# Attention with signs, then a mixture of experts: signs turned by DMA, counts in wide products, a new order at the seams

## Chip, cores and metric

The kernel runs on one core of a Trainium2 chip. The metric is the time of one execution in device microseconds. The core has five engines with a queue of instructions each: TensorE (PE in the profile; PEld are its weight loads), VectorE (DVE), ScalarE (ACT), GpSimd (POOL) and SyncE (SP, which only issues DMAs here). Each queue runs in its written order; the engines meet at semaphores. A trace of one execution is at hand for the kernel before.

## What is computed

The input is x with 4 batches of 2048 tokens and 256 features. First an attention without softmax, with signs for queries and keys:

```python
Q = sign(x * sign(bv_q)); K = sign(x * sign(bv_k)); V = x * sign(bv_v)
scores = einsum('btd,bsd->bts', Q, K) / 16
attn = where(causal, sigmoid(4 * scores), 0)
x1 = layernorm(x + einsum('bts,bsd->btd', attn, V))
```

Then a mixture of 32 experts of size 256, each token to its best expert, with a capacity of 320 tokens per expert in the order of the tokens:

```python
probs = softmax(x1 @ w_router); top1 = argmax(probs); gate = max(probs)
pos = number of earlier tokens with the same top1;  accepted = pos < 320
y = (silu(rows @ w_gate[e]) * (rows @ w_up[e])) @ w_down[e]
out = layernorm(x1 + where(accepted, gate * y, 0))
```

## The kernel before

The work has an attention part and an expert part, and one program for each engine (`block.sync`, `block.gpsimd`, `block.scalar`, `block.tensor`, `block.vector`) that runs through both.

**Attention.** A batch of 2048 tokens has four query groups g (512 tokens each; G counts them over all batches). A step k is one pair (g, j): group g against 128 keys j, 40 steps per batch: 4, 8, 12 and 16 of them for g = 0 to 3. In a step TensorE makes the scores four steps ahead (`scores`, L746: bf16 products of `k_t` and `q_t`), ScalarE takes the sigmoid twice (`weights`, L593 and L595: once rounded into `hl_ring`, once in full), VectorE takes the difference (`low`, L987), and TensorE adds weights times values in three products per 128 tokens (`values`, L780 to L782: high times high, high times low, low times high, which keeps float32 accuracy).

Queries come from `signs` on ScalarE (L570: signs of 512 tokens into the one buffer `sgn`), `turn_signs` on TensorE (L791: eight 128x128 transposes into PSUM bank M1), `queries` on VectorE (L977: the copy into `q_t`), and `keys` on ScalarE (L584: `q_t` times the sign of the two biases into `k_t`). Values come from `values_signed` (GpSimd), `values_high` (ScalarE), `values_low` (GpSimd).

When a group is summed, side work follows: residual and statistics (VectorE), `rstd` (GpSimd, L389 to L401), `normalise` (ScalarE, L603), `turn_x1` (TensorE, L799), `copy_x1t` (ScalarE), `router` (TensorE, L807), `copy_lgt`, `turn_logits`, `pick` (VectorE: maximum and one-hot rows), `counts` (TensorE: how many earlier tokens chose the same expert), `place` and `gate` (VectorE), and `scatter` (GpSimd, L424), which writes each token's row into its slot of `expert_rows` in DRAM. The tables at L42 to L60 give the step at which each engine does each piece for each group; `AHEAD` means that groups 0 and 1 of a batch are prepared in the batch before it. The order on each engine is thus written out by hand.

SP loads `xall` a batch ahead and stores the normalised rows (`store_alone`) in a fixed order with waits (L286 to L292).

**Passage.** After the last step the last group's side work runs alone, then rows are scattered, SP waits for all scatters (L313) and loads the first experts' rows (`load_xs`). `keep_warm` (L740) lets TensorE repeat a product with no use, in the head and in the passage.

**Experts.** A turn n per expert, four per loop iteration. TensorE: `gate_up(n, 0)`, `turn_x(n + 1)`, `down(n - 1)`, `gate_up(n, 1)`. The rows come as a high part (`high_x`, ScalarE, L691) and a low part (`low_x`, VectorE, L1168); the weights too (`high_weights`, `low_weights`, L1096). `combine` on VectorE ends with the row statistics `zmv` (L1203). GpSimd then runs `second_rstd` (L494 to L500), `numbers` (L484: token numbers of the next rows) and `store` (L509: one scatter of rows to the output for each of three tiles of an expert); between them ScalarE's `second_norm` (L707) writes the rows `o_s`. GpSimd's turn before is:

```python
if n >= 3:
    store(R, n - 3, range(1))
if n >= 2:
    second_rstd(R, n - 2)
numbers(R, n)
if n >= 3:
    store(R, n - 3, range(1, CT))
```

Of the kernel before, what the change touches and what calls it, by code (L numbers as in the profile page):

```python
# [17 lines left out]
ALU = mybir.AluOpType  # L18
# [13 lines left out]
GT = 4  # L32
# [9 lines left out]
SUM = {0: (2, 4), 1: (11, 13), 2: (22, 24), 3: (40, 40)}  # L42
STATS = {3: 1, 0: 6, 1: 14, 2: 25}
NORM = {3: (6, 6, 7, 7), 0: (11, 11, 12, 12), 1: (23, 23, 24, 24), 2: (30, 31, 31, 32)}
TURN = {3: 6, 0: 11, 1: 21, 2: 29}
COPY = {3: 9, 0: 16, 1: 25, 2: 32}
ROUTE = {3: 7, 0: 15, 1: 24, 2: 30}
LCOPY = {3: 10, 0: 19, 1: 26, 2: 34}
LTURN = {3: 7, 0: 16, 1: 26, 2: 32}
PICK = {3: 9, 0: 18, 1: 28, 2: 34}  # L50
COUNT = {3: 9, 0: 19, 1: 28, 2: 35}
EXPS = {3: 11, 0: 20, 1: 31, 2: 39}
PLACE = {3: 10, 0: 21, 1: 31, 2: 39}
GATE = {3: (16, 16), 0: (21, 22), 1: (32, 33), 2: (38, 39)}
AHEAD = (0, 1)
SIGN = {2: 5, 3: 18, 0: 23, 1: 35}
PREP = {2: 4, 3: 16, 0: 24, 1: 33}
QUERY = {2: 6, 3: 20, 0: 30, 1: 39}
KEY = {1: (2, 2), 2: (12, 16), 3: (27, 32), 0: (38, 39)}
VHIGH = {2: 14, 3: 25, 0: 33, 1: 39}  # L60


def bass_postln_attn_moe_kernel(nc, x, bv_q, bv_k, bv_v, w_router, w_gate, w_up, w_down, out):
# [25 lines left out]
    with ExitStack() as ctx:  # L89
# [25 lines left out]
        sgn = sb("sgn", [P, GT, D], BF16)  # L115
        q_t = sb("q_t", [P, DC, T], BF16)
# [47 lines left out]
        small_in = sem("small_in")  # L164
# [5 lines left out]
        bsgn_ready = sem("bsgn_ready")  # L170
        qksgn_ready = sem("qksgn_ready")
# [5 lines left out]
        qt_ready = sem("qt_ready")  # L177
        kt_ready = sem("kt_ready")
# [12 lines left out]
        x1t_ready = sem("x1t_ready")  # L191
        lgt_done = sem("lgt_done")
# [69 lines left out]
        def _(sp):  # L262
# [5 lines left out]
            for n, v in enumerate((bv_q, bv_k)):  # L268
                sp.dma_start(bvec[:, n, :], v.rearrange("(c p) -> p c", p=P),
                             allow_slow_non_contiguous=True).then_inc(small_in, 16)  # L270
            sp.dma_start(bv_row[:, :], bv_v.partition_broadcast(P)).then_inc(small_in, 16)
            sp.dma_start(w_r[:, :, :], w_router.rearrange("(c p) e -> p c e", p=P)).then_inc(small_in, 16)
            for q in range(1, NG):
                load_x(0, q)
# [62 lines left out]
        def _(pool):  # L337
# [126 lines left out]
            pool.wait_ge(bsgn_ready, 2)  # L464
# [90 lines left out]
        def _(act):  # L555
# [5 lines left out]
            act.wait_ge(small_in, 64)  # L561
            s_.activation(bsgn[:, :, :], bvec[:, :, :], ACT.Sign).then_inc(bsgn_ready, 1)
            s_.activation(bv_row[:, :], bv_row[:, :], ACT.Sign).then_inc(bsgn_ready, 1)
            act.wait_ge(bsgn_ready, 2)

            def signs(b, q):
                act.wait_ge(x_in[q], (b + 1) * 16)

                atleast(act, sgn_turned, b * NG + q)
                s_.activation(sgn[:, :, :], xall[:, bass.ds(b * (T // P) + GT * q, GT), :], ACT.Sign)\  # L570
                    .then_inc(sgn_ready, 1)
# [8 lines left out]
            def keys(b, q, c):  # L580

                n = b * NG + q
                act.wait_ge(qt_ready, n + 1)
                s_.activation(k_t[:, c, q * GQ:(q + 1) * GQ], q_t[:, c, q * GQ:(q + 1) * GQ], ACT.Copy,  # L584
                              scale=qk_sgn[:, c:c + 1]).then_inc(kt_ready, 1)
# [82 lines left out]
            signs(0, 0)  # L668
            signs(0, 1)
            act.wait_ge(qksgn_ready, 1)  # L670
            for c in range(DC):
                keys(0, 0, c)
            values_high(0, 0)
# [63 lines left out]
        def _(pe):  # L737
            mm = nc.tensor.matmul

            def keep_warm(n, bank=0, moving=q_t[:, 0, 0:GQ]):  # L740
# [5 lines left out]
            def scores(b, k):  # L746
# [3 lines left out]
                if j == 0:  # L750
                    pe.wait_ge(qt_ready, b * NG + g + 1)
# [5 lines left out]
                for c in range(DC):  # L757
                    last = mm(o, k_t[:, c, j * P:(j + 1) * P], q_t[:, c, g * GQ + lo:(g + 1) * GQ],  # L758
# [26 lines left out]
            def turn_signs(b, q):  # L785
# [3 lines left out]
                for c in range(DC):  # L789
                    for i in range(GT):  # L790
                        last = nc.tensor.transpose(o[:, c, i * P:(i + 1) * P], sgn[:, i, c * P:(c + 1) * P],  # L791
# [11 lines left out]
            def router(G):  # L803
                pe.wait_ge(x1t_ready, DC * (G + 1))
                for c in range(DC):
                    for i in range(GT):
# [8 lines left out]
            def counts(G):  # L815
# [4 lines left out]
                for i in range(GT):  # L820
                    o = ps[:, M0, i * E:(i + 1) * E]
                    mm(o, tri[:, :], rows[:, i, :], start=True, stop=False)
                    for h in range(i):
                        mm(o, onesb[:, :], rows[:, h, :], start=False, stop=False)
                    last = mm(o, onesb[:, :], rows[:, GT, :], start=False, stop=True)
                last.then_inc(counts_done, 1)

            def batch(b, first, last):
                for k in range(NS):
# [5 lines left out]
                    for g in (3, 0, 1, 2):  # L835
# [3 lines left out]
                        if k == TURN[g]:  # L839


                            prepared = b * NG + 2 + sum(PREP[q] < k for q in (2, 3, 0, 1))
                            if last:
                                prepared = min(prepared, B * NG)
# [9 lines left out]
                    for q in range(NG):  # L854
                        if k == PREP[q] and not (q in AHEAD and last):
                            bb = b + 1 if q in AHEAD else b


                            atleast(pe, qt_ready, bb * NG + q)
                            turn_signs(bb, q)  # L860
# [5 lines left out]
            pe.wait_ge(qt_ready, 1)  # L866
            turn_signs(0, 1)
            keep_warm(6, moving=identb[:, :])
            for k in range(SB):
                scores(0, k)  # L870
            keep_warm(2, bank=M0)
# [6 lines left out]
            keep_warm(20)  # L878
# [28 lines left out]
            def gate_up(R, n, f):  # L907
                e, p = R * U + n, n % 2
                if f == 0:
                    pe.wait_ge(wl_ready, e + 1)  # L910
                    pe.wait_ge(xh_ready, e + 1)
                    pe.wait_ge(xl_ready, e + 1)
                atleast(pe, h_ready, FC * (e - 1) + f + 1)
                for u in range(2):
                    o = ps[:, 2 + 2 * f + u, 0:CAP]
                    for c in range(DC):
# [3 lines left out]
                        mm(o, wh, x_l[:, p, c, :], start=False, stop=False)  # L920
                        last = mm(o, wl, x_h[:, p, c, :], start=False, stop=(c == DC - 1))  # L921
# [29 lines left out]
            keep_warm(8, bank=M0)  # L951
# [12 lines left out]
        def _(dve):  # L964
# [7 lines left out]
            def queries(b, q):  # L972
# [4 lines left out]
                v_.tensor_copy(q_t[:, :, q * GQ:(q + 1) * GQ], o).then_inc(qt_ready, 1)  # L977
# [126 lines left out]
            def batch(b, first, last):  # L1104
                for k in range(NS):
# [20 lines left out]
                    for q in range(NG):  # L1126
                        if k == QUERY[q] and not (q in AHEAD and last):
                            queries(b + 1 if q in AHEAD else b, q)

            queries(0, 0)  # L1130
            queries(0, 1)

# [11 lines left out]
            low_weights(0, 0)  # L1144
# [7 lines left out]
            v_.tensor_copy(x1_t[:, 1, :], ps[:, M0 + 1, :]).then_inc(x1t_ready, 1)  # L1152
            low_weights(0, 1)
# [8 lines left out]
            dve.wait_ge(zmv_clear, 1)  # L1162

# [88 lines left out]
```

## Time and profile before

| | us |
|---|---|
| median of three runs | 599.86 (599.64 to 600.53) |
| the profiled execution | 600.7 |
| its span, first to last instruction | 599.0 |
| TensorE busy | 555.3 |
| TensorE weight loads busy | 478.3 |
| VectorE busy | 398.8 |
| ScalarE busy | 383.2 |
| GpSimd busy | 386.5 |

Busy means the union of an engine's instructions. Matmuls overlap one another, so their mean durations are longer than the distance from one start to the next; the starts show what one costs in the queue. The attention lasts to about 320 us of the span, the passage to about 349, the experts to about 577.

### The profile page before, as it was taken

Reading aid. Unit: us, or ns where it says so; the run is one execution under the profiler, and the core shown is the slowest. Engines: PE = TensorE matmul, PEld = TensorE weight load, DVE = VectorE, ACT = ScalarE, POOL = GpSimd, SP = SyncE. Lnnn points to the kernel's source line nnn. Section 1 sums busy time; section 2 is a strip of 40 time slices with the busy share of each in tenths; the row PEclk is TensorE's granted clock in tenths of the full one; section 3 lists DMA queues with packets and bytes.
Section 4 is the critical chain, followed back from the end, with each engine's and each line's share of the span. In section 5 each row is a group of like instructions: output and inputs, shape, how many; then the busy total and the mean of one; then the engine's idle time right before and its main releaser. Section 6 shows DMA issues by size and latency. Waiting matters only on the chain. (4 is left out here: it accounts for less than half of the span.)

```text
span 599.0 us, 13890 instructions
## 1 busy us (share of the span) xinstructions
PE 555.3 (93%) x4197; PEld 478.3 (80%) x4236; DVE 398.8 (67%) x1015; ACT 383.2 (64%) x755; POOL 386.5 (65%) x579
## 2 busy tenths in 40 slices
PE   5999999999999999999998989999999999999940
PEld 4889888898988989889896378888888888888830
DVE  1646778758686676966766337777777777777730
ACT  4897778978779788697782125555555555565530
POOL 3562777778766777768763604766666766677772
PEclk9999999999999999999999799999999999999995
DMA  8991131233302332063110135666666666666300
GB/s 266 367 328 45 68 108 37 71 107 107 107 33 72 102 106 100 26 202 112 66 51 6 54 110 165 181 186 175 205 174 191 189 203 182 189 180 193 112 21 24
DMA packets 68207, 78.16 MB, mean 130 GB/s; under 512 B 7934, under 2 KB 59374, under 8 KB 68160
## 3 DMA queue, kind: packets, MB, share of 16 engines
q1 hardware_dynamic: 60992, 63.26, 34.8%
q0 software_dynamic: 7168, 14.30, 6.6%
q8 instruction: 26, 0.43, 0.3%
q14 instruction: 21, 0.17, 0.1%
HBM read 44.29 MB, written 37.90 MB: 137 GB/s over the span
## 5 line engine op out<-in xcount | busy, mean ns | idle before, releaser
L780 PE MATMUL ps<-v_hl,hl_ring 128*128 128x256 f32 x544 | 176.0, 324 | 0.0
L781 PE MATMUL ps<-v_hl,hl_ring 128*128 128x256 f32 x544 | 153.3, 282 | 0.0
L782 PE MATMUL ps<-v_hl,hl_ring 128*128 128x256 f32 x544 | 153.1, 281 | 0.0
L509 POOL DMA_INDIRECT out_dram<-alone,ids x96 | 98.4, 1025 | 54.9 <-ACT alone L707 34.1
L780 PEld LDWEIGHTS ps<-v_hl,hl_ring 128*128 128x128 f32 x544 | 103.3, 190 | 15.3 <-issue 1.4
L987 DVE TENSOR_TENSOR hl_ring<-ps,hl_ring 128x512 fp32r<-128x512 f32 (+3 forms) x160 | 93.2, 601 | 18.9 <-ACT ps L595 13.5
L781 PEld LDWEIGHTS ps<-v_hl,hl_ring 128*128 128x128 f32 x544 | 103.5, 190 | 2.4
L782 PEld LDWEIGHTS ps<-v_hl,hl_ring 128*128 128x128 f32 x544 | 103.1, 190 | 0.0
L593 ACT ACTIVATE hl_ring<-ps 128x512 fp32r<-128x512 f32 (+3 forms) x160 | 85.6, 535 | 15.7 <-PE ps L761 13.8
L424 POOL DMA_INDIRECT expert_rows<-xrow,slot x64 | 64.5, 1008 | 45.9 <-issue 32.3
L934 PE MATMUL ps<-xall,a_buf 128*128 128x256 f32 (+1 forms) x384 | 92.9, 384 | 1.0 <-DVE a_buf L1176 1.0
L595 ACT ACTIVATE ps<-ps 128x512 f32<-128x512 f32 (+3 forms) x160 | 86.7, 542 | 0.0
L698 ACT ACTIVATE a_buf<-ps 128x320 f32<-128x320 f32 x64 | 28.0, 437 | 91.7 <-PE ps L921 91.7
L758 PE MATMUL ps<-q_t,k_t 128*128 128x512 bf16 (+3 forms) x284 | 78.1, 348 | 6.9 <-DVE hl_ring L987 3.3
L919 PE MATMUL ps<-hl_ring,v_hl 128*128 128x320 f32 x256 | 82.5, 322 | 0.2
L921 PE MATMUL ps<-hl_ring,v_hl 128*128 128x320 f32 x256 | 79.0, 309 | 0.0
L920 PE MATMUL ps<-hl_ring,v_hl 128*128 128x320 f32 x256 | 79.0, 309 | 0.0
L934 PEld LDWEIGHTS ps<-xall,a_buf 128*128 128x128 f32 (+1 forms) x384 | 61.1, 172 | 21.9 <-issue 10.6
L1176 DVE TENSOR_TENSOR a_buf<-a_buf,ps 128x320 f32<-128x320 f32 x64 | 31.2, 487 | 47.8 <-ACT a_buf L698 46.5
L919 PEld LDWEIGHTS ps<-hl_ring,v_hl 128*128 128x128 f32 x256 | 48.0, 188 | 12.8 <-issue 12.8
L707 ACT ACTIVATE alone<-z,zrs 128x256 f32<-128x256 f32 (+1 forms) x96 | 50.4, 590 | 11.2 <-POOL zrs L500 10.8
L920 PEld LDWEIGHTS ps<-hl_ring,v_hl 128*128 128x128 f32 x256 | 48.1, 188 | 0.0
(124 smaller groups left out, 1007.4 us busy)
## 6 DMA issues: line engine op xcount, KB each, us to landing
expert_rows<-xs SPq DMA_DIRECT2D x40, 258.0 KB, 6.0
xs<-expert_rows SPq DMA_DIRECT2D x32, 258.0 KB, 3.0
xall<-in_L_attn_x_dram SPq DMA_DIRECT2D x16, 512.0 KB, 4.5
out_dram<-alone SPq DMA_DIRECT2D x16, 512.0 KB, 3.3
xall<-in_L_ffn_w_gate_dram SPq DMA_DIRECT2D x32, 256.0 KB, 3.8
xall<-in_L_ffn_w_up_dram SPq DMA_DIRECT2D x32, 256.0 KB, 4.0
xall<-in_L_ffn_w_down_dram SPq DMA_DIRECT2D x32, 256.0 KB, 4.6
xs<-expert_rows SPq DMA_DIRECT2D x32, 64.5 KB, 3.1
```

Of the source, the lines that this page charges most:

```text
L509: g_.indirect_dma_start(out=out_rows, out_offset=bass.IndirectOffsetOnAxis(ap=ids[0:rows, n % U, t:t + 1], axis=0), in_=o_s[0:rows, p, t, ...
L593: s_.activation(hl_ring[:, 0, k % WRING, lo:GQ], ps[:, k % SB, lo:GQ], ACT.Sigmoid, scale=0.25)\
L595: s_.activation(ps[:, k % SB, lo:GQ], ps[:, k % SB, lo:GQ], ACT.Sigmoid, scale=0.25)\
L758: last = mm(o, k_t[:, c, j * P:(j + 1) * P], q_t[:, c, g * GQ + lo:(g + 1) * GQ], start=(c == 0), stop=(c == DC - 1 and not diag))
L780: mm(o, ah, v_hl[:, 0, j, :], start=(j == 0 and i % 2 == 0), stop=False, skip_group_check=True)
L781: mm(o, ah, v_hl[:, 1, j, :], start=False, stop=False, skip_group_check=True)
L782: last = mm(o, al, v_hl[:, 0, j, :], start=False, stop=(j == GT * g + i), skip_group_check=True)
L919: mm(o, wh, x_h[:, p, c, :], start=(c == 0), stop=False)
L920: mm(o, wh, x_l[:, p, c, :], start=False, stop=False)
L921: last = mm(o, wl, x_h[:, p, c, :], start=False, stop=(c == DC - 1))
L934: last = mm(o, act_h[:, p, f, t * P:t * P + m], raw[:, s, 4 + f, :], start=(f == 0), stop=(f == FC - 1))
L987: v_.tensor_tensor(hl_ring[:, 1, r, lo:GQ], ps[:, k % SB, lo:GQ], hl_ring[:, 0, r, lo:GQ].bitcast(F32), ALU.subtract).then_inc(al_ready, 1)
```

## The change

- **Signs.** In the first batch, the signs are turned as before, by TensorE. In batches 1 to 3 SP turns them with one transposing DMA per group, from `sgn` (now laid out by feature half first) into `q_t` (now by group). `turn_signs` and `queries` for these groups go from TensorE and VectorE; waits on `qt_ready` become waits on the DMA's semaphore `qt_in`. ScalarE overwrites `sgn` only after the DMA is through. SP's order of loads, stores and turns is written anew.
- **Counts.** Five wide products in place of fourteen with 32 columns.
- **Head.** Each of the small loads has its own semaphore. VectorE makes one half of the first keys and the first high values; the first scores come ahead of the second group's turn.
- **Passage.** `low_weights` of the first two experts move behind the last scatter; `router` waits for each half of its input; fewer warm-up products (20 to 15, 8 to 4).
- **Experts and tail.** `gate_up(n, 0)` has the products with the low rows last, behind a wait of their own. GpSimd's turn has a new order, in the loop and after it.
- **Side work.** Most entries of the step tables move by a step or a few.

```diff
-SIGN = {2: 5, 3: 18, 0: 23, 1: 35}
-PREP = {2: 4, 3: 16, 0: 24, 1: 33}
+SIGN = {2: 0, 3: 18, 0: 23, 1: 37}
+PREP = {2: 4, 3: 18, 0: 26, 1: 31}
-KEY = {1: (2, 2), 2: (12, 16), 3: (27, 32), 0: (38, 39)}
-VHIGH = {2: 14, 3: 25, 0: 33, 1: 39}
+KEY = {1: (2, 2), 2: (10, 17), 3: (27, 34), 0: (38, 39)}
+VHIGH = {2: 13, 3: 24, 0: 35, 1: 39}
...
+            def turn_signs(b, q):
+
+                sp.wait_ge(sgn_ready, b * NG + q + 1)
+                sp.wait_ge(scores_ready, (b - 1) * NS + min(NS, OFF[3] + GT * q + GT))
+                sp.dma_start(q_t[:, q, :, :].rearrange("p c (i t) -> p (c i) t", t=P),
+                             sgn[:, :, :, :].rearrange("p c i d -> p (c i d)"), transpose=True).then_inc(qt_in, 16)
...
             for b in range(1, B):
-                for q in range(NG):
-
-                    sp.wait_ge(v_ready, (b - 1) * NG + q + 1)
-                    sp.wait_ge(sgn_ready, (b - 1) * NG + q + 1)
-                    load_x(b, q)
-                    store_alone((b - 1) * NG + q, q % 2)
+                G = (b - 1) * NG
+                if b > 1:
+                    turn_signs(b - 1, 2)
+                    store_alone(G - 1, (NG - 1) % 2)
+                next_x(b, 0)
+                store_alone(G, 0)
+                next_x(b, 1)
+                if b > 1:
+                    turn_signs(b - 1, 3)
+                next_x(b, 2)
+                store_alone(G + 1, 1)
+                turn_signs(b, 0)
+                next_x(b, 3)
+                store_alone(G + 2, 0)
+                turn_signs(b, 1)
+            turn_signs(B - 1, 2)
+            store_alone((B - 1) * NG - 1, (NG - 1) % 2)
+            turn_signs(B - 1, 3)
...
-                if n >= 3:
-                    store(R, n - 3, range(1))
                 if n >= 2:
                     second_rstd(R, n - 2)
+                if n >= 3:
+                    store(R, n - 3, range(CT - 1, CT))
                 numbers(R, n)
-                if n >= 3:
-                    store(R, n - 3, range(1, CT))
+                if n >= 2:
+                    store(R, n - 2, range(CT - 1))
...
             turn(RL, 3)
-            store(RL, 1, range(1))
             second_rstd(RL, 2)
-            store(RL, 1, range(1, CT))
-            store(RL, 2, range(1))
+            store(RL, 1, range(CT - 1, CT))
+            store(RL, 2, range(CT - 1))
             second_rstd(RL, 3)
-            store(RL, 2, range(1, CT))
+            store(RL, 2, range(CT - 1, CT))
             store(RL, 3)
...
-            act.wait_ge(small_in, 64)
+            act.wait_ge(bvec_in, 32)
             s_.activation(bsgn[:, :, :], bvec[:, :, :], ACT.Sign).then_inc(bsgn_ready, 1)
...
+                if b > 0:
+                    atleast(act, qt_in, 16 * ((b - 1) * NG + q))
+                atleast(act, sgn_turned, min(b * NG + q, NG))
...
             def router(G):
-                pe.wait_ge(x1t_ready, DC * (G + 1))
...
                 for c in range(DC):
+                    if G == B * NG - 1 and c == 1:
+                        pe.wait_ge(x1t_late, 1)
+                    else:
+                        pe.wait_ge(x1t_ready, DC * G + c + 1)
...
-                for i in range(GT):
-                    o = ps[:, M0, i * E:(i + 1) * E]
-                    mm(o, tri[:, :], rows[:, i, :], start=True, stop=False)
-                    for h in range(i):
-                        mm(o, onesb[:, :], rows[:, h, :], start=False, stop=False)
-                    last = mm(o, onesb[:, :], rows[:, GT, :], start=False, stop=True)
-                last.then_inc(counts_done, 1)
+                mm(logits, tri[:, :], rows[:, 0:GT, :], start=True, stop=False, skip_group_check=True)
+                for h in range(GT - 1):
+                    mm(logits[:, h + 1:GT, :], onesb[:, :],
+                       rows[:, h, :].unsqueeze(1).broadcast_to([P, GT - 1 - h, E]), start=False, stop=False,
+                       skip_group_check=True)
+                mm(logits, onesb[:, :], rows[:, GT, :].unsqueeze(1).broadcast_to([P, GT, E]), start=False, stop=True,
+                   skip_group_check=True).then_inc(counts_done, 1)
...
-            keep_warm(20)
+            keep_warm(15)
...
                         mm(o, wh, x_h[:, p, c, :], start=(c == 0), stop=False)
-                        mm(o, wh, x_l[:, p, c, :], start=False, stop=False)
-                        last = mm(o, wl, x_h[:, p, c, :], start=False, stop=(c == DC - 1))
+                        mm(o, wl, x_h[:, p, c, :], start=False, stop=False)
+                if f == 0:
+                    pe.wait_ge(xl_ready, e + 1)
+                for u in range(2):
+                    o = ps[:, 2 + 2 * f + u, 0:CAP]
+                    for c in range(DC):
+                        wh = w_h[:, p, 2 * u + c, f * P:(f + 1) * P]
+                        last = mm(o, wh, x_l[:, p, c, :], start=False, stop=(c == DC - 1))
...
-            keep_warm(8, bank=M0)
+            keep_warm(4, bank=M0)
...
             queries(0, 0)
+            dve.wait_ge(qt_ready, 1)
+            v_.tensor_scalar(k_t[:, 1, 0:GQ], q_t[:, 0, 1, :], qk_sgn[:, 1:2], None, ALU.mult).then_inc(kt_ready, 1)
+            dve.wait_ge(vs_ready, 1)
+            v_.tensor_copy(v_hl[:, 0, 0:GT, :], v_f32).then_inc(vh_ready, 1)
             queries(0, 1)
...
             statistics(G, 1)
-            low_weights(0, 0)
...
-            v_.tensor_copy(x1_t[:, 1, :], ps[:, M0 + 1, :]).then_inc(x1t_ready, 1)
-            low_weights(0, 1)
+            v_.tensor_copy(x1_t[:, 1, :], ps[:, M0 + 1, :]).then_inc(x1t_late, 1)
...
+            dve.wait_ge(scattered[1], 16 * GT * B * NG // 2)
+            low_weights(0, 0)
+            low_weights(0, 1)
```

## Rows read from the trace of the kernel before

**Rows 1.** Busy time by stretch (us): stretch, length, engines, granted clock, DMA.

```profile
166.32:243.85 77.53, 75.22 (x685) 67.54 (x693) 56.35 (x149) 62.62 (x133) 57.13 (x68) 1.00 0.25 80
348.80:577.10 228.30, 227.14 (x1338) 193.51 (x1338) 167.47 (x407) 124.53 (x217) 145.98 (x272) 1.00 0.57 168
```

**Rows 2.** Timeline of TensorE's weight loads, batch 0: start, us, instruction, count.

```profile
23.88 0.45 PEld L791 LDWEIGHTS ps<-identb,sgn 128*128 128x128 bf16 x8
24.29 0.15 PEld L758 LDWEIGHTS ps<-q_t,k_t 128*128 128x128 bf16 x2
```

**Rows 3.** Timeline of TensorE around one group's counts, last batch.

```profile
316.56 0.19 PE L822 MATMUL ps<-hot,tri 128*128 128x32 bf16 x1
...
316.92 0.37 PE L780 MATMUL ps<-v_hl,hl_ring 128*128 128x256 f32 x1
```

**Rows 4.** DMA issues of the page: count, KB each, median us to landing.

```profile
expert_rows<-xs SPq DMA_DIRECT2D x40, 258.0 KB, 6.0
xs<-expert_rows SPq DMA_DIRECT2D x32, 258.0 KB, 3.0
xall<-in_L_attn_x_dram SPq DMA_DIRECT2D x16, 512.0 KB, 4.5
```

**Rows 5.** Timeline of ScalarE, batches 1 and 2.

```profile
158.66 0.55 ACT L595 ACTIVATE ps<-ps 128x384 f32<-128x384 f32 x1
...
197.57 1.08 ACT L570 ACTIVATE sgn<-xall 128x1024 bf16<-128x1024 f32 x1
```

**Rows 6.** Timeline of TensorE's weight loads, batch 2.

```profile
168.59 0.13 PEld L758 LDWEIGHTS ps<-q_t,k_t 128*128 128x128 bf16 x2 [0.39 <-issue]
...
208.16 0.12 PEld L758 LDWEIGHTS ps<-q_t,k_t 128*128 128x128 bf16 x2
```

**Rows 7.** Timeline of the head, three engines; in brackets idle before, and releaser.

```profile
1.88 0.46 SPq L269 DMA_DIRECT2D bvec<-in_L_attn_bv_k_dram  x1
...
7.86 0.20 ACT L562 ACTIVATE bsgn<-bvec 128x4 f32<-128x4 f32 x1 [3.87 <-DMA w_r<-in_L_ffn_w_router_dram]
...
13.90 1.23 DVE L1134 TENSOR_TENSOR v_hl<-z,v_hl 128x1024 fp32r<-128x1024 f32 x1 [0.32 <-ACT v_hl L578]
```

**Rows 8.** DMA issues in the first 8 us: count, KB each, us to landing.

```profile
bvec<-in_L_attn_bv_k_dram SPq DMA_DIRECT2D x1, 1.0 KB, 2.9
```

**Rows 9.** Timeline of the passage, three engines.

```profile
323.37 1.09 POOL L389 TENSOR_SCALAR small<-mv 128x4 f32<-128x4 f32 x1 [8.75 <-DVE mv L1009]
...
347.84 0.82 DVE L1168 TENSOR_TENSOR hl_ring<-ps,hl_ring 128x640 fp32r<-128x640 f32 x1 [11.51 <-ACT hl_ring L691]
...
348.78 0.19 PEld L919 LDWEIGHTS ps<-hl_ring,v_hl 128*128 128x128 f32 x1 [0.55 <-issue]
```

**Rows 10.** Groups by line, GpSimd: count, busy us, mean ns, idle before.

```profile
L389 POOL TENSOR_SCALAR small<-mv 128x4 f32<-128x4 f32 x16 | 4.8, 298 | 13.1 <-DVE mv L1009 12.7
```

**Rows 11.** Timeline of GpSimd in the expert loop.

```profile
368.41 0.24 POOL L494 TENSOR_SCALAR zrs<-zmv 128x3 f32<-128x3 f32 x1 [1.62 <-DVE zmv L1203]
...
482.03 0.24 POOL L494 TENSOR_SCALAR zrs<-zmv 128x3 f32<-128x3 f32 x1 [0.31 <-DVE zmv L1203]
...
483.62 0.20 POOL L500 TENSOR_TENSOR zrs<-zrs 128x3 f32<-128x3 f32 x1
483.92 0.31 POOL L484 COPY ids<-xs 128x2 uint32<-128x2 uint32 x2
485.33 1.12 POOL L509 DMA_INDIRECT out_dram<-alone,ids  x1 [1.10 <-ACT alone L707]
...
487.98 0.98 POOL L509 DMA_INDIRECT out_dram<-alone,ids  x1 [0.30 <-issue]
```

**Rows 12.** Timeline of the tail, GpSimd and VectorE.

```profile
577.14 1.11 POOL L509 DMA_INDIRECT out_dram<-alone,ids  x1 [0.60 <-issue]
...
578.41 0.29 DVE L1203 BATCH_NORM_AGGREGATE zmv<-zst 128x2 f32<-128x6 f32 x3
...
588.25 0.91 POOL L509 DMA_INDIRECT out_dram<-alone,ids  x1 [0.30 <-issue]
```

More of the change, by code:

```diff
@@ L163, in bass_postln_attn_moe_kernel @@
         x_in = [sem(f"x_in{q}") for q in range(NG)]
-        small_in = sem("small_in")
+        bvec_in = sem("bvec_in")
+        bv_row_in = sem("bv_row_in")
+        w_r_in = sem("w_r_in")
         zero_step = sem("zero_step")
@@ L269, in _ @@
                 sp.dma_start(bvec[:, n, :], v.rearrange("(c p) -> p c", p=P),
[L270 to L273, printed above, removed]
+                             allow_slow_non_contiguous=True).then_inc(bvec_in, 16)
+            sp.dma_start(bv_row[:, :], bv_v.partition_broadcast(P)).then_inc(bv_row_in, 16)
+            load_x(0, 1)
+            sp.dma_start(w_r[:, :, :], w_router.rearrange("(c p) e -> p c e", p=P)).then_inc(w_r_in, 16)
+            for q in range(2, NG):
                 load_x(0, q)
@@ L668, in _ @@
             signs(0, 0)
+            act.wait_ge(bv_row_in, 16)
+            s_.activation(bv_row[:, :], bv_row[:, :], ACT.Sign).then_inc(bv_row_ready, 1)
+            act.wait_ge(qksgn_ready, 1)
+            keys(0, 0, 0)
             signs(0, 1)
[L670 to L673, printed above, removed]
             batch(0, True, False)
@@ L750, in scores @@
                 if j == 0:
-                    pe.wait_ge(qt_ready, b * NG + g + 1)
+                    if b == 0:
+                        pe.wait_ge(qt_ready, g + 1)
+                    else:
+                        pe.wait_ge(qt_in, 16 * ((b - 1) * NG + g + 1))
                 if j == GT * g:
@@ L757, in scores @@
                 for c in range(DC):
-                    last = mm(o, k_t[:, c, j * P:(j + 1) * P], q_t[:, c, g * GQ + lo:(g + 1) * GQ],
+                    last = mm(o, k_t[:, c, j * P:(j + 1) * P], q_t[:, g, c, lo:GQ],
                               start=(c == 0), stop=(c == DC - 1 and not diag))
@@ L790, in turn_signs @@
                     for i in range(GT):
-                        last = nc.tensor.transpose(o[:, c, i * P:(i + 1) * P], sgn[:, i, c * P:(c + 1) * P],
+                        last = nc.tensor.transpose(o[:, c, i * P:(i + 1) * P], sgn[:, c, i, :],
                                                    identb[:, :])
@@ L839, in batch @@
                         if k == TURN[g]:
-                            prepared = b * NG + 2 + sum(PREP[q] < k for q in (2, 3, 0, 1))
-                            if last:
-                                prepared = min(prepared, B * NG)
+                            prepared = NG if b > 0 else 2 + sum(PREP[q] < k for q in (2, 3))
                             atleast(pe, slot_ready, G)
@@ L854, in batch @@
                     for q in range(NG):
[L855 to L860, printed above, removed]
+                        if first and k == PREP[q] and q not in AHEAD:
+                            pe.wait_ge(qt_ready, q)
+                            turn_signs(0, q)
             pe.wait_ge(consts, 10)
@@ L1126, in batch @@
                     for q in range(NG):
-                        if k == QUERY[q] and not (q in AHEAD and last):
-                            queries(b + 1 if q in AHEAD else b, q)
+                        if first and k == QUERY[q] and q not in AHEAD:
+                            queries(0, q)
             queries(0, 0)
+            dve.wait_ge(qt_ready, 1)
+            v_.tensor_scalar(k_t[:, 1, 0:GQ], q_t[:, 0, 1, :], qk_sgn[:, 1:2], None, ALU.mult).then_inc(kt_ready, 1)
+            dve.wait_ge(vs_ready, 1)
+            v_.tensor_copy(v_hl[:, 0, 0:GT, :], v_f32).then_inc(vh_ready, 1)
             queries(0, 1)
```

66 lines of the change are left out of this document (37 added, 29 removed).

## Prediction

> **What bounds the kernel now.** I read the busy times by stage first. In a steady batch of the attention TensorE is busy 75.22 of 77.53 us, with the granted clock at 1.00, while VectorE has 56, ScalarE 63 and GpSimd 57 us of work; in the expert stage it is busy 227.14 of 228.30 us [rows 1]. So in these two stages the time is TensorE's queue: work taken off that queue counts in full, work taken off another engine counts only where TensorE was seen to wait. Three stretches remain where TensorE has no work of its own, and there a chain of single instructions sets the time: the head (to about 16 us), the passage between attention and experts, and the tail after the last down projection. I read those as timelines, engine by engine, and the DMA issues for the price of transfers.
>
> **Signs turned by DMA.** Twelve groups (batches 1 to 3) lose eight TensorE transposes each. One group holds the engine from 23.88 to 24.29 us, 0.41 us [rows 2], so 12 x 0.41 = 4.9 us leave TensorE's queue. The twelve VectorE copies that emptied PSUM go too; VectorE is not the limit, so I count nothing for them. In their place SP issues twelve transposing DMAs of 256 KB, SBUF to SBUF. The trace has none. The nearest transfers of that size land 3.0 us after issue (a load of 258 KB) and 6.0 us (a store of 258 KB through a full queue); between them stands the 512 KB load with 4.5 us [rows 4]. I take 4.5 us, as a transfer in a mostly idle queue, and keep 3.0 and 6.0.
>
> Is there room for it? The tight group is q = 1. ScalarE would make its signs after step 37, whose second sigmoid ends at 159.21 us in batch 1; with 1.08 us of signs and, by my estimate, 0.5 us for the two gate activations ahead of them it is done at 160.8 us. TensorE needs the result for the scores that it starts at 168.59 us [rows 5, 6]. That is 7.8 us. For q = 3 the signs end at 198.65 us and the scores start at 208.16 us, 9.5 us [rows 5, 6]; q = 2 and q = 0 have more than 12. All three prices fit, so the transfer costs nothing in the forecast; its cover is the three to five steps of scores and values between. If it came late, three queues would stop: ScalarE, whose next signs (step 0) wait for the old ones to be read, with all later sigmoids behind them; TensorE at its scores; and SP, with a store and a load behind the transpose. SP's own new waits stand behind stores of finished rows, which are ready before the signs are, so they add none.
>
> **Counts.** Fourteen 32-column products hold TensorE from 316.56 to 316.92 us, 0.36 us [rows 3]. Five wide ones stream 128 + 96 + 64 + 32 + 128 = 448 columns. A 128-column bf16 instruction took 0.41 / 8 = 0.051 us [rows 2], so 3.5 x 0.051 = 0.18 us. Fifteen groups inside the attention give 15 x 0.18 = 2.7 us. The sixteenth lies in the passage and waits for VectorE; nothing.
>
> **Side work placed anew.** TensorE's idle time in a batch is 2.3 us [rows 1], so the new steps can win or lose about that much per batch at the bounds. I take zero.
>
> Attention: 4.9 + 2.7 = 7.6 us gained.
>
> **Head.** The second bias load is issued at 1.88 us and lands 2.9 us after issue [rows 7, 8], before 5 us, but ScalarE starts on them at 7.86 us, since its wait also covers the router weights [rows 7]. With a wait of their own the chain starts up to 2.9 us earlier. VectorE gets more to do before its first residual of weights, among it a copy of 1,024 columns for the high values; the elementwise operation of that size took 1.23 us [rows 7]. Bounds: 2.9 us if this hides, 2.9 - 1.2 = 1.7 us if it stands in the chain. The first product cannot start before that residual, so I take 1.7.
>
> **Passage.** Two pieces count. VectorE's low weights no longer run beside the first GpSimd operation of the variance chain, which took 1.09 us where the mean of its sixteen is 0.30 [rows 9, 10]: 0.8 us. The first gate product started at 348.78 us, behind the 0.82 us low part and eight warm-up matmuls; now it can start when the low part does, at 347.84 us [rows 9]: 0.9 us. Sum 1.7 us. The router now waits for each half of its input by itself; the part of one copy that this may save I leave out. The shorter warm-ups (20 to 15, 8 to 4) stand beside other engines' work and cost nothing unless the clock falls; the low weights now come after the last scatter, beside a load of rows. In the steady expert stage the split of the low products moves nothing: the same 24 products, and the low part is ready early.
>
> **Experts and tail.** Here the order of GpSimd's queue changes in every turn, and this is the part that I weigh most. Before, a turn ran: variance chain, row numbers, three scatters. The chain starts at 482.03 us and its last operation ends at 483.82; the copies of numbers start at 483.92, the first scatter at 485.33 us, and the third ends at 488.96: 6.93 us of work [rows 11]. TensorE's pace, from 368.41 to 482.03 us over sixteen turns, is 7.10 us [rows 11]. So GpSimd had 0.17 us to spare per turn. The new order is chain, one scatter, numbers, two scatters. A scatter right behind the chain waits 0.60 us, as the tail shows, where the old order had 0.10 us of gap; the first scatter of a burst takes 1.12 us, and behind the numbers the 1.10 us gap stays [rows 11, 12]. The new turn: 1.8 (chain) + 0.60 + 1.12 + 0.31 (numbers) + 1.10 + 1.12 + 0.30 + 0.98 = 7.33 us, more than TensorE's 7.10. GpSimd becomes the pace. Bounds for the gap behind the chain: 0.30 us, as between two scatters, which gives 7.03 and no loss; 1.10 us, as behind the numbers, which gives 7.83. The tail's 0.60 lies between the same two instructions, so I take it.
>
> The end under 7.33: the second chain starts at 368.41 us; 29 turns later, 368.41 + 29 x 7.33 = 581.0, starts that of expert 30; without numbers the next needs 1.8 + 0.60 + 1.12 + 2 x 1.28 = 6.1 us, so expert 31 starts at 587.1; its chain, one scatter of expert 30 and three of its own are 1.8 + 0.60 + 1.12 + 3 x 1.28 = 7.4 us: 594.5. The last scatter now ends at 588.25 + 0.91 = 589.2 us [rows 12]. Experts and tail lose 5.3 us.
>
> **Sum.** -7.6 - 1.7 - 1.7 + 5.3 = -5.7 us. The profiled execution took 600.7 us (span 599.0 and 1.7 around it), 0.84 above the median of 599.86. So 595.0 on its own scale, 594.2 as a median. A difference under 0.2% (1.2 us) can't be told from none here.
>
> **Rival 1: the tail is truly shorter.** If the gap behind the chain is hidden, GpSimd keeps TensorE's pace. Then expert 31's chain starts when its statistics end, 578.41 + 0.29 = 578.7 us, and the last scatter ends 7.4 us later at 586.1, 3.1 us before the old end [rows 12]. For it: the sum of 7.33 is only 0.23 above 7.10. Against: the 0.60 stands in the row. Time: 599.86 - 11.0 - 3.1 = 585.8.
>
> **Rival 2, slower: the transposing DMA is late.** With a landing of T us after the signs, TensorE loses T - 7.8 at q = 1 and T - 9.5 at q = 3, three times each. At T = 9.6 this is (1.8 + 0.1) x 3 = 5.7 us and the forecast gain is gone; at 10.9 it is (3.1 + 1.4) x 3 = 13.5 us and the time 608. For it: no row shows such a transfer, and eight blocks one after another may not go at a copy's rate. Against: the three rows end at 6.0 us. The Trainium skill, VectorE: DVE Perf Modes, section "The three transpose paths", gives 1309 ns for a 128x128 bf16 block through the DMA, which for eight blocks in series is an estimate of 10.5 us and would make this rival come true. Its page DMA: Bandwidth & Descriptors, section "Latency and other measured facts", gives an effective 261 GB/s instead, by estimate 1 us of streaming, which would not. No run before this one shows which holds.
>
> **Rival 3: a longer gap.** With 0.85 us behind the chain (the loop computes semaphore values in registers, which the tail does not), a turn is 7.58 us, 29 x 0.25 = 7.3 us more: 601.5.
>
> **How the numbers follow.** Forecast (589 to 599) 0.46; rival 1 (583 to 588) 0.25; rival 2 (597 and up) 0.15; rival 3 (599 to 608) 0.09; others 0.05. The range 583 to 602 leaves out most of rival 2 and the far end of rival 3, some 0.2. Faster: 0.45 + 0.25 + 0.04 = 0.74; within 0.2%: 0.06; slower: 0.20.
>
> **What would show it.** Steady batches about 2 us shorter, with signs and counts as above; the first GpSimd operation of the passage at 0.3 us; GpSimd's chains in the loop 7.3 us apart without waiting for statistics, and TensorE with gaps there. Wrong: chains 7.1 us apart (rival 1), scores waiting for a transposing DMA (rival 2).

## The result, and the profile after

| | before | after |
|---|---|---|
| median, us | 599.64 (15 runs) | 602.12 (15 runs) |
| ratio | | 1.0048, 95% interval 1.0034 to 1.0061 |
| profiled execution, span | 600.7, 599.0 | 603.33, 601.6 |

The changed kernel is half a per cent slower. The time lies 0.1 us above the range that was given, and on the other side of zero than the forecast. To see where it went, I cut both profiled executions at the same four places: the first and the last product of weights and values, the first gate product, and the end of the last scatter to the output. These are TensorE's rows of before (start, us, instruction):

```profile
16.76 0.47 PE L780 MATMUL ps<-v_hl,hl_ring 128*128 128x256 f32 x1
...
320.49 0.28 PE L782 MATMUL ps<-v_hl,hl_ring 128*128 128x256 f32 x1
...
348.81 0.39 PE L919 MATMUL ps<-hl_ring,v_hl 128*128 128x320 f32 x1
```

and the same of after, with GpSimd's last scatter (that of before is in [rows 12]):

```profile
17.30 0.47 PE L817 MATMUL ps<-v_hl,hl_ring 128*128 128x256 f32 x1
...
314.91 0.28 PE L819 MATMUL ps<-v_hl,hl_ring 128*128 128x256 f32 x1
...
340.25 0.38 PE L953 MATMUL ps<-hl_ring,v_hl 128*128 128x320 f32 x1
...
590.88 0.91 POOL L539 DMA_INDIRECT out_dram<-alone,ids  x1 [0.30 <-issue]
```

| stage, us | before | after | moved by | predicted |
|---|---|---|---|---|
| head, to the first product of values | 16.76 | 17.30 | +0.5 | -1.7 |
| attention | 303.73 | 297.61 | -6.1 | -7.6 |
| passage | 28.32 | 25.34 | -3.0 | -1.7 |
| experts and tail | 240.35 | 251.54 | +11.2 | +5.3 |
| sum | 589.16 | 591.79 | +2.6 | -5.7 |

Three stages came within 2.3 us of their terms; the fourth lost twice what was reckoned. Of the 8.3 us between the predicted and the measured sum the experts and tail hold 5.9, the head 2.2 and the attention 1.5; the passage gave 1.3 back.

**Experts.** Busy time by stretch (columns as in [rows 1]): a steady batch, then the first gate product to the last chain.

```profile
164.62:239.37 74.75, 73.05 (x616) 64.96 (x624) 52.99 (x144) 62.74 (x133) 57.20 (x69) 1.00 0.35 97
340.22:584.70 244.48, 232.63 (x1339) 194.16 (x1338) 169.29 (x414) 119.55 (x218) 158.56 (x278) 0.99 0.52 160
```

The batch of 77.53 us now takes 74.75, with 2.17 us less on TensorE. In the experts TensorE was busy for all but 1.2 us up to the end of its work in [rows 1]. Now it stands idle for 11.9 us of the stretch: 5.9 of them lie in gaps between its products, the rest behind its last product, which ends at 578.76 us. Its busy time grew too, by 5.5 us for as many products; the views don't show why. On the page of after, 5.1 us of the gaps are waits for VectorE's `a_buf`, and VectorE waits 63.0 us (46.5 before) for ScalarE's. The view of waits shows whom ScalarE waits for (us in total, times, longest), before and then after:

```profile
ACT alone L707 <- POOL zrs L500: 10.8, 10, 4.3
```

```profile
ACT alone L741 <- POOL zrs L530: 106.9, 30, 5.3
...
POOL zrs L524 <- DVE zmv L1247: 11.7, 2, 11.4
```

ScalarE's `second_norm` waits for GpSimd's chain in 30 turns of 32, ten times as long as before, and GpSimd itself waits for VectorE's statistics only at the first two. GpSimd is the pace. One of its turns in the loop, with the starts of its neighbours:

```profile
480.95 0.52 POOL L524 TENSOR_SCALAR zrs<-zmv 128x3 f32<-128x3 f32 x1
...
488.52 0.37 POOL L524 TENSOR_SCALAR zrs<-zmv 128x3 f32<-128x3 f32 x1
488.87 0.18 POOL L525 TENSOR_TENSOR zrs<-zmv,mone 128x3 f32<-128x3 f32 x1
489.20 0.89 POOL L527 TENSOR_TENSOR zrs<-zrs,mhalf 128x3 f32<-128x3 f32 x1
490.23 0.20 POOL L530 TENSOR_TENSOR zrs<-zrs 128x3 f32<-128x3 f32 x1
491.14 1.03 POOL L539 DMA_INDIRECT out_dram<-alone,ids  x1 [0.71 <-ACT alone L741]
492.17 0.32 POOL L514 COPY ids<-xs 128x2 uint32<-128x2 uint32 x2
493.57 1.01 POOL L539 DMA_INDIRECT out_dram<-alone,ids  x1 [1.08 <-issue]
494.89 0.97 POOL L539 DMA_INDIRECT out_dram<-alone,ids  x1 [0.31 <-issue]
495.89 0.51 POOL L524 TENSOR_SCALAR zrs<-zmv 128x3 f32<-128x3 f32 x1
```

Two gaps are open in front of scatters, 0.71 us behind the chain and 1.08 behind the numbers, where [rows 11] show one; the turn is 7.37 us. The one ahead of it, whose first operation takes 0.52 us and not 0.37, has 7.57. A few are longer still, among them the one that starts at 495.89:

```profile
359.50 0.24 POOL L524 TENSOR_SCALAR zrs<-zmv 128x3 f32<-128x3 f32 x1 [0.33 <-DVE zmv L1247]
...
413.79 0.43 POOL L524 TENSOR_SCALAR zrs<-zmv 128x3 f32<-128x3 f32 x1
...
504.60 0.27 POOL L524 TENSOR_SCALAR zrs<-zmv 128x3 f32<-128x3 f32 x1
...
578.80 0.28 POOL L524 TENSOR_SCALAR zrs<-zmv 128x3 f32<-128x3 f32 x1
```

From 413.79 to 495.89 us, eleven turns, the mean is 7.46; over all 29 from 359.50 to 578.80 it is 7.56, since four took 8.07 to 8.71 us (the last of these from 495.89 to 504.60).

What the stretched operations have in common stands on VectorE, which subtracts the low weights (L1136) once a turn. Two of the meetings, VectorE and GpSimd:

```profile
398.30 1.22 DVE L1136 TENSOR_TENSOR v_hl<-xall,v_hl 128x1024 fp32r<-128x1024 f32 x1
398.34 1.92 POOL L527 TENSOR_TENSOR zrs<-zrs,mhalf 128x3 f32<-128x3 f32 x1
...
495.08 1.22 DVE L1136 TENSOR_TENSOR v_hl<-xall,v_hl 128x1024 fp32r<-128x1024 f32 x1
```

The operation that takes 0.89 us in the turn above takes 1.92 beside the subtraction. The first operation of the chain at 495.89, which takes 0.24 us at 359.50, takes 0.51 and ends 0.10 us after the subtraction; in 21 turns it ends 0.08 to 0.10 us after it. In each of the four long turns the subtraction falls on a longer piece: a copy, a scatter, the operation at 398.34, and the last gap and scatter before 504.60. The kernel before has one such turn, of 8.33 us from 503.33:

```profile
511.66 0.26 POOL L494 TENSOR_SCALAR zrs<-zmv 128x3 f32<-128x3 f32 x1
```

There the first scatter starts only at 508.02, 0.18 us behind a subtraction; in the turns from 371.70 us to there it had started within 0.14 us of one. TensorE shows no gap by it: it is busy for all of the 60 us from 500 to 560.

### The profile page after: what moved, and what is told of

Read it like the earlier page. It is cut to its first block and busy times, and to the rows that moved or that the text cites. A ratio compares the mean times of both kernels' runs of the same rounds, so it can differ in the third digit from the quotient of the medians.

```text
span 601.6 us, 13371 instructions
## 1 busy us (share of the span) xinstructions
PE 553.4 (92%) x3947; PEld 470.1 (78%) x3985; DVE 393.5 (65%) x1005; ACT 376.5 (63%) x753; POOL 393.9 (65%) x579
## 5 line engine op out<-in xcount | busy, mean ns | idle before, releaser
L974 PE MATMUL ps<-xall,a_buf 128*128 128x256 f32 (+1 forms) x384 | 95.0, 389 | 5.9 <-DVE a_buf L1220 5.1
L627 ACT ACTIVATE hl_ring<-ps 128x512 fp32r<-128x512 f32 (+3 forms) x160 | 85.7, 535 | 17.4 <-PE ps L798 15.0
L953 PE MATMUL ps<-hl_ring,v_hl 128*128 128x320 f32 x256 | 79.4, 322 | 0.0
L954 PE MATMUL ps<-hl_ring,v_hl 128*128 128x320 f32 x256 | 76.0, 309 | 0.0
L961 PE MATMUL ps<-hl_ring,v_hl 128*128 128x320 f32 x256 | 47.9, 309 | 0.0
L407 POOL TENSOR_TENSOR v_hl<-z,v_hl 128x1024 fp32r<-128x1024 f32 x15 | 36.0, 2401 | 14.7 <-ACT v_hl L609 14.6
```

The source lines that it names most:

```text
L627: s_.activation(hl_ring[:, 0, k % WRING, lo:GQ], ps[:, k % SB, lo:GQ], ACT.Sigmoid, scale=0.25)\
L953: mm(o, wh, x_h[:, p, c, :], start=(c == 0), stop=False)
L954: mm(o, wl, x_h[:, p, c, :], start=False, stop=False)
L974: last = mm(o, act_h[:, p, f, t * P:t * P + m], raw[:, s, 4 + f, :], start=(f == 0), stop=(f == FC - 1))
```

## The experiments

Ratios are to the kernel before, run on the same chip; 1.0048 is the changed kernel's.

### GpSimd's order

`old_turn`: the changed kernel, GpSimd's turn (written short here) and tail as before.

```diff
-    second_rstd(n - 2); store(n - 3, last tile); numbers(n); store(n - 2, tiles 0, 1)
+    store(n - 3, tile 0); second_rstd(n - 2); numbers(n); store(n - 3, tiles 1, 2)
```

> The changed kernel with GpSimd's turn and tail in the order of the kernel before; all else stays changed. Theory 1 (the new order is the whole loss: its turn of 7.56 us in the mean is longer than TensorE's 7.10, and the stretch from the first gate product to the end of the last scatter grew from 240.4 to 251.6 us): that stretch falls back to about 240.4 us, the time to 602.1 - 11.2 = 590.9. Theory 2 (the split of the low products, the late low weights or the earlier start of the experts cost it): the stretch stays near 251 us, the time near 602.

590.47 us, ratio 0.9853 (0.9829 to 0.9876). The stage falls from 251.5 to 240.0 us. Theory 1. So the rest of the change is worth 9.5 us.

`new_turn_alone`: the kernel before with the reverse of this edit alone.

> The kernel before with nothing but GpSimd's new turn and tail. Theory 1: from the first gate product at 348.8 us the stretch takes 251.6 instead of 240.4 us, the time is 599.9 + 11.2 = 611. Theory 2: the order by itself costs little, 600, and is better by up to 3 us for its shorter tail.

610.44 us, 1.0166 (1.0148 to 1.0185). Theory 1 again: the order by itself costs some 11 us, in either kernel. The long turns come again in the same four places (8.05, 8.18, 8.25 and 8.71 us), so they aren't chance. What is dear about it, the split of the burst or the rows that it waits for (the gap of 0.71 us is put down to ScalarE's rows)? `split_burst` keeps the split, but scatters only rows that are one turn older (its tail, not shown here, is that of the kernel before):

```diff
-    second_rstd(n - 2); store(n - 3, last tile); numbers(n); store(n - 2, tiles 0, 1)
+    second_rstd(n - 2); store(n - 3, tile 0); numbers(n); store(n - 3, tiles 1, 2)
```

> The changed kernel with GpSimd's turn as chain, first scatter, numbers, two scatters, but all three scatters of the same expert, one turn older, whose rows ScalarE has long written; tail in the old order. Theory A (the split of the burst costs, as each burst pays an open gap in front of its first scatter): turn 7.4 to 7.6 us as in the changed kernel, and the tail up to 3.1 us longer: 602 to 605. Theory B (in the changed kernel the scatters wait for rows that ScalarE writes only behind the chain): the wait is gone, TensorE sets the pace, 591.

612.16 us, 1.0214 (1.0190 to 1.0237). One turn of it:

```profile
477.57 0.20 POOL L530 TENSOR_TENSOR zrs<-zrs 128x3 f32<-128x3 f32 x1
478.53 1.12 POOL L539 DMA_INDIRECT out_dram<-alone,ids  x1 [0.76 <-ACT alone L742]
479.66 0.32 POOL L514 COPY ids<-xs 128x2 uint32<-128x2 uint32 x2
481.01 0.98 POOL L539 DMA_INDIRECT out_dram<-alone,ids  x1 [1.03 <-POOLq L517]
482.30 0.93 POOL L539 DMA_INDIRECT out_dram<-alone,ids  x1 [0.30 <-issue]
483.23 0.51 POOL L524 TENSOR_SCALAR zrs<-zmv 128x3 f32<-128x3 f32 x1
```

The gaps are the same, 0.76 and 1.03 us, with rows written long before: theory A. The releaser named in the first gap is only the last semaphore that the profile saw. Its time was missed by 7 us: besides turns of 7.4 to 7.5 us it has more long ones, of 8.6 and more, in which the subtraction falls on a scatter. ScalarE also waits six times, 20.1 us in all, for scatters of the older rows to leave its output buffer, which it doesn't in the changed kernel.

`numbers_first` puts the burst together again by one move:

```diff
+    numbers(n)
     second_rstd(n - 2)
     store(n - 3, last tile)
-    numbers(n)
     store(n - 2, tiles 0, 1)
```

> The changed kernel with one move: the row numbers stand ahead of the variance chain, so that the three scatters of a turn are one burst again. Theory A (a burst of scatters pays one open gap in front of it, 0.71 us, and the split into one and two pays two, 0.71 and 1.08): turn 0.32 + 0.1 to 0.5 + 1.9 + 0.71 + 1.03 + 0.30 + 1.01 + 0.30 + 0.97 = 6.6 to 7.0 us, below TensorE's 7.10; TensorE sets the pace again and the tail is 3.1 us shorter than in the kernel before: 602.1 - 11.2 - 3.1 = 587.8. Theory B (the 1.08 us belong to the numbers, wherever they stand): turn about 7.6 us as now, time 602.

586.32 us, 0.9770 (0.9747 to 0.9793): faster than both kernels. Its turn:

```profile
485.37 0.32 POOL L514 COPY ids<-xs 128x2 uint32<-128x2 uint32 x2
486.01 0.24 POOL L524 TENSOR_SCALAR zrs<-zmv 128x3 f32<-128x3 f32 x1 [0.32 <-issue]
...
487.60 0.20 POOL L530 TENSOR_TENSOR zrs<-zrs 128x3 f32<-128x3 f32 x1
488.51 1.38 POOL L539 DMA_INDIRECT out_dram<-alone,ids  x1 [0.71 <-ACT alone L741]
490.19 1.00 POOL L539 DMA_INDIRECT out_dram<-alone,ids  x1 [0.30 <-issue]
491.49 0.99 POOL L539 DMA_INDIRECT out_dram<-alone,ids  x1 [0.30 <-DMA out_dram<-alone,ids]
```

Behind the numbers 0.32 us are left of the 1.08, so theory A. The subtraction now falls on the first scatter, which takes 1.38 us. Chains are 7.10 us apart (25 turns from 372.40 to 549.92 us), and TensorE has no gap (busy time by stretch):

```profile
344.00:560.00 216.00, 216.00 (x1273) 183.95 (x1272) 162.89 (x396) 123.04 (x210) 151.65 (x265) 1.00 0.60 175
```

`old_turn_new_tail` asks whether the tail or the loop made the 4.2 us between `numbers_first` and `old_turn`:

```diff
-    store(1, tile 0); chain(2); store(1, tiles 1, 2); store(2, tile 0); chain(3); store(2, tiles 1, 2); store(3)
+    store(1, tiles 0, 1); chain(2); store(1, tile 2); store(2, tiles 0, 1); chain(3); store(2, tile 2); store(3)
```

> The changed kernel with GpSimd's turn of the kernel before in the loop and, behind the loop, one scatter fewer left for the end (two, chain, one, two, chain, one, three). Theory 1 (numbers_first gained its 4.2 us over old_turn by its loop, which moves two scatters of each expert a turn earlier so that GpSimd arrives at the tail with less to do): the tail by itself only puts off the two last chains, as GpSimd already comes to them late: 589 to 591. Theory 2 (the order of the tail is what gained): 587.

589.81 us, 0.9854 (0.9830 to 0.9878), as `old_turn`: the order of the tail by itself gains nothing, so theory 2 is out. That the short tail needs the two scatters that the loop takes a turn earlier is argued, not shown. And not all of the 4.2 us lie here: the two profiled executions differ by 3.0 us, of which the stage has 1.6 (240.0 and 238.5) and the head 1.5.

### Attention

`narrow_counts`: the fourteen products of 32 columns in the changed kernel.

```diff
-                mm(logits, tri[:, :], rows[:, 0:GT, :], ...)
+                for i in range(GT):
+                    mm(o, tri[:, :], rows[:, i, :], start=True, stop=False)
...
```

> The changed kernel with the fourteen narrow products per count. Theory 1 (TensorE's queue sets the attention): its 15 counts there cost 5.17 us of distance from start to start instead of 2.59, the time rises by 2.6 to 604.7. Theory 2 (they stand where TensorE waits anyway): 602.1.

602.62 us, 1.0058 (1.0039 to 1.0076): 0.6 us more than the changed kernel, within the error of both. Its attention took 298.42 us, that of the ten other profiles with wide counts and free keys 296.86 to 298.01, mean 297.40. So by this one profile the wide counts are worth about 1.0 us (0.4 to 1.6). What is left, 303.73 - 298.42 = 5.3, belongs to the signs and the moved side work together; no run tells these two apart. Neither theory as it stood: TensorE's queue is 2.6 us shorter, but only about 1.0 us of that reaches the time. TensorE's idle time is 4.1 us in this attention and 4.9 to 7.9 in four with wide counts (after, `changed_again`, `numbers_first`, `old_turn`).

`keys_behind_signs` makes the transposing DMA visible. In batches 1 to 3 ScalarE's keys of group 2 stand directly behind its signs.

```diff
                         if k == SIGN[q]:
                             signs(bb, q)
+                            if q == 2 and b > 0:
+                                for c in range(DC):
+                                    keys(b, q, c)
```

> The changed kernel with ScalarE's keys of group 2, in batches 1 to 3, put directly behind its signs of that group, so that ScalarE waits in the open for the transposing DMA. Theory 1 (the transfer lands some 4.5 us after the signs, as the prediction took it, between 3.0 and 6.0): three waits of ScalarE of 3 to 6 us, the time up to 3 x 5 = 15 us longer, 605 to 617. Rival (eight blocks one after another, 1.3 us each): three waits of about 10 us, 620 to 632.

One execution, 621.27 us. ScalarE's timeline, and below it the view of its waits (us in total, times, longest):

```profile
89.34 1.04 ACT L599 ACTIVATE sgn<-xall 128x1024 bf16<-128x1024 f32 x1
94.29 1.33 ACT L618 ACTIVATE k_t<-q_t,qk_sgn 128x512 bf16<-128x512 bf16 x2 [3.91 <-DMA q_t<-sgn]
```

```profile
ACT k_t L618 <- DMA q_t<-sgn: 12.1, 3, 4.6
```

Three waits of 4.0 us in the mean and 4.6 at most: the transfer is what theory 1 says. The total fits the rival's, and only the waits tell them apart: of the 19 us over the changed kernel 12 are ScalarE's own, and behind the first wait TensorE's granted clock was down to 0.72 from 95 to 101 us as well. What the other 7 us are made of is not told apart further.

### Head

`changed_again` is the changed kernel, profiled once more.

> The changed kernel unchanged, for a second profile of its head. Theory H (the head of the first profile came late by chance: VectorE's half of the first keys started 0.14 us behind GpSimd's first product of values and took 2.35 us beside it, where it takes 0.35 alone): with the key half ahead of GpSimd the first product of values starts at 14.0 us, otherwise at 15.5 to 17.3. Rival: it is always 2.35 us, 17.3.

One execution, 601.4 us. The timelines of the first profile, then of this one:

```profile
8.34 2.34 POOL L400 TENSOR_TENSOR z<-xall,bv_row 128x1024 f32<-128x1024 f32 x1 [4.59 <-ACT bv_row L704]
8.48 2.35 DVE L1172 TENSOR_SCALAR k_t<-q_t,qk_sgn 128x512 bf16<-128x512 bf16 x1
```

```profile
8.38 0.35 DVE L1172 TENSOR_SCALAR k_t<-q_t,qk_sgn 128x512 bf16<-128x512 bf16 x1
8.50 2.44 POOL L400 TENSOR_TENSOR z<-xall,bv_row 128x1024 f32<-128x1024 f32 x1 [4.76 <-ACT bv_row L704]
...
14.38 0.47 PE L817 MATMUL ps<-v_hl,hl_ring 128*128 128x256 f32 x1
```

Theory H: the first product of values at 14.38 instead of 17.30 us. The head has two courses, told apart by 0.1 us in who comes first. Of the eleven profiles of the changed kernel and its variants in which nothing held GpSimd back, five had the key half (VectorE's half of the first keys) first (0.35 us, first product 14.0 to 15.0) and six had it behind GpSimd's product (1.8 to 2.4 us, first product 14.6 to 17.4).

`low_values_first` makes the low part of the first values ahead of the copy of the second group.

```diff
-            queries(0, 1)
             dve.wait_ge(vh_ready, 1)
             v_.tensor_tensor(v_hl[:, 1, 0:GT, :], v_f32, ...)
+            queries(0, 1)
```

> The changed kernel with one move in the head: VectorE makes the low part of the first values ahead of its copy of the second group's signs, which waits 3.05 us for a turn that now stands behind four scores on TensorE. Theory 1 (that wait is why the first product of values came 0.55 us later than before although the first scores came 2.7 us earlier): the first residual of weights starts at 15.2 us instead of 16.2, the time falls by 1.0 to 601.1. Theory 2 (the residual waits for the sigmoids or the gain is swallowed by the experts): 602.1.

600.34 us, 1.0007 (0.9993 to 1.0020): 2.5 us less than the changed kernel, and the intervals don't meet. But its profile fell on the early course, with a first product at 14.32 us, where the changed kernel has 14.38 on that course; so the profile doesn't show what the edit did. `numbers_and_low_values_first` has this edit and that of `numbers_first`.

> The two edits that helped by themselves, together: row numbers ahead of the chain, and in the head the low part of the first values ahead of the second group's copy. If they add up: 586.3 - 1.8 = 584.5. If the second one's gain was the chance of the head's state in those executions: 586.3.

587.18 us, 0.9786 (0.9759 to 0.9813), no better than `numbers_first`. Its key half came late (1.82 us), and the first product still started at 14.56 us, where the other five on that course had 15.5 to 17.4: there the edit helps the head. What it is worth in the whole stays open, as one pair shows 2.5 us and the other none. `numbers_first_keys_alone` is `numbers_first` with one more edit, that GpSimd waits for the key half:

```diff
             pool.wait_ge(bv_row_ready, 1)
+            pool.wait_ge(k0_ready, 1)
             values_signed(0, 0)
```

> The kernel with the row numbers ahead of the chain, and GpSimd's first product of values held back until VectorE has made its half of the first keys. Theory H: the key half takes 0.35 us in every execution, the first product of values starts at 14.0 to 14.5 us, the time is 585.5 to 586.5 and its spread of 3.2 us shrinks to about 1.5. Rival (the values, now later, stand in the chain): 0.5 us more than without the wait, 586.8.

586.81 us, 0.9786 (0.9758 to 0.9814). The key half took 0.35 us, but neither time nor spread (583.88 to 588.95) improved; the rest of theory H fails. In that execution the granted clock was 0.65 from 17 to 20 us, so the key half isn't all that varies.

### Passage

`low_weights_in_passage`: the two subtractions back at their old places.

```diff
             statistics(G, 1)
+            low_weights(0, 0)
...
             v_.tensor_copy(x1_t[:, 1, :], ps[:, M0 + 1, :]).then_inc(x1t_late, 1)
+            low_weights(0, 1)
...
-            low_weights(0, 0)
-            low_weights(0, 1)
```

> The changed kernel with VectorE's low weights of the first two experts back in the passage, beside GpSimd's variance chain and behind the second copy of the turned rows. Theory 1 (beside VectorE's subtraction GpSimd's first operation of the chain takes 1.09 us instead of 0.21, and the chain sets the passage): 0.9 us more, 603.0. Rival (the 0.9 is swallowed later in the passage): 602.1.

604.19 us, 1.0072 (1.0053 to 1.0091), some 1.4 us above the changed kernel, though the intervals overlap. The passage took 26.71 us, in the eleven profiles with the weights late 25.11 to 26.07 (mean 25.56):

```profile
315.34 1.19 DVE L1136 TENSOR_TENSOR v_hl<-xall,v_hl 128x1024 fp32r<-128x1024 f32 x1
315.51 1.09 POOL L419 TENSOR_SCALAR small<-mv 128x4 f32<-128x4 f32 x1 [9.16 <-DVE mv L1049]
```

In the changed kernel that operation takes 0.21 us. Theory 1.

## Why the prediction was wrong, point by point

- **Experts and tail: the step that failed, by size.** The mechanism stood: the new order opens a second gap, GpSimd's turn grows past TensorE's 7.10 us, and GpSimd becomes the pace; `old_turn` and `new_turn_alone` show that this order is the whole loss. The term "7.33 us" was too small by 0.23 a turn, 29 x 0.23 = 6.7 us; the first turns and the end together took 0.8 us less than reckoned. The sum put together pieces that were read where nothing disturbed them, and left out VectorE's subtraction of the low weights, though the passage's term counted just that meeting (1.09 us instead of 0.30). In the new order it falls on GpSimd's queue in every turn: the chain takes 1.91 to 2.06 us instead of 1.8, as its first operation stretches from 0.24 to 0.37 and 0.52, and four long turns add 3.4 us, 0.1 per turn. The gap behind the chain was taken from the tail (0.60); in the loop it is 0.71 to 0.77. The three scatters took 0.2 us less than reckoned. That the subtraction is what stretches GpSimd's operations is read from the traces; `low_weights_in_passage` moves it in the passage and shows it there, but no run moves it within the loop. With TensorE as the pace the slip at 503.33 opened no gap on TensorE; with GpSimd as the pace each one stays. Rival 3 gave nearly this time (7.58 us, 601.5), though half by another cause, and with other stages that gained 8.6 us where it had 11.0; that it came so near is partly luck.
- **Signs.** 5.3 us, together with the moved side work, against 4.9. The transposing DMA costs no time on the path, as said: ScalarE's open wait of 4.6 us at most fits the 4.5 us taken and the 7.8 us of room, and in the changed kernel's view of waits no engine waits for it. So rival 2 is out. The estimate of 10.5 us is out with it, eight times the 1309 ns that the Trainium skill, VectorE: DVE Perf Modes, section "The three transpose paths", gives for one block; for eight blocks in one DMA this run differs from that estimate.
- **Counts.** About 1.0 us against 2.7. The products did get shorter by about that much, but "work taken off that queue counts in full" did not hold for them; TensorE was idle for longer instead.
- **Head.** +0.5 in the profiled execution, -2.4 in the second one, against -1.7: a term that has two values. ScalarE began 2.75 us earlier (5.11 instead of 7.86 us), as reckoned; the first course then lost it behind the key half. The row of [rows 7] that priced VectorE's extra work had no GpSimd operation beside it.
- **Passage.** 3.0 us against 1.7. The two pieces came as worked out (1.09 to 0.21 us; the gate product 0.11 us behind the start of the low part). The rest lies within what the passage varies by from one execution to the next: in `new_turn_alone`, whose passage is that of the kernel before, it took 26.90 us with a granted clock of 1.00, where the profile before has 28.32 us with 0.88. What the router's two waits gave no run shows.
- **Rival 1** needed the gap hidden. `numbers_first`, another order, comes near its time (585.8 forecast, 586.3 measured); its profile has 1.9 us less than before in the experts and tail, where the rival had 3.1.

## What to carry to other kernels

Before an engine off the critical path gets a new order, add up its turn with every gap and compare it with the pace: 0.17 us of spare time in 7.10 is a bound, not slack. Look, too, at what the other engines do beside each operation in its new place. In this kernel the scatters belong in one burst, with the short operations ahead of it. And a stage whose bound has changed gets nothing back from gains in the others.

## What was not expected of the hardware

- Of VectorE and GpSimd the later one was held until the other was done: VectorE's 512-column bf16 product took 0.35 us when it started 0.12 us ahead of GpSimd's 2.44 us product, and 2.35 us when it started 0.14 us behind; it then ended 0.15 us after GpSimd's. GpSimd's small operation took 1.09 us behind VectorE's 1.19 us subtraction, and ended 0.07 us after it; alone it took 0.21.
- TensorE's clock. In the late head it was busy for 0.41 of 3 us, and in the next 3 us the granted clock was 0.52, that is mostly the lower level of 1.2 GHz (columns as above).

```profile
8.00:11.00 3.00, 0.41 (x8) 0.26 (x6) 2.96 (x3) 1.98 (x3) 2.34 (x1) 1.00 1.10 367
11.00:14.00 3.00, 3.00 (x18) 2.08 (x19) 0.44 (x1) 1.09 (x2) 0.00 (x0) 0.52 1.06 379
```

- A transposing DMA of 256 KB holds SP's queue for 1.24 us (this line's durations in ns: minimum, median, maximum), where a plain load of 258 KB held it for 0.37 in the median:

```profile
L296 SPq DMA_TRANSPOSE q_t<-sgn x12: 1232/1244/1350, 58.8 to 271.1; - x12
```

- Why the first scatter of a burst stands 0.71 us behind the chain, and 1.08 us behind the numbers, stays open; `split_burst` shows only that it isn't the age of the rows.
